# Counting edges per node pair: the copies of the counts moved to ScalarE, the loop laid out in full

## The diff under test

ACT copies all four areas of a half. DVE no longer copies any; its compares for a group wait for the last matmuls of the group two before, by `s_cm[1]` in place of a counter that PE raised. The loops of the three engines over the 22 steps become plain sequences of instructions.

```diff
@@ ScalarE
-                    with act.Fori(0, STEPS) as i:
+                    for i in range(STEPS):
                         for h in range(2):
...
-                            for q, half in ((0, 0), (0, 1), (1, 0)):
+                            for q, half in ((0, 0), (0, 1), (1, 0), (1, 1)):
                                 keep_running(i, h, q, half)
@@ TensorE
-                    pe.sem_inc(s_cs, 2)
...
-                    with pe.Fori(0, STEPS) as i:
+                    for i in range(STEPS):
...
-                                pe.sem_inc(s_cs, 1)
@@ VectorE
-                    def keep_running(i, s):
-
-                        n = dve.value_load(nidx[0:1, bass.ds(i * 4 + s, 1)], min_val=0, max_val=NT - 1)
-                        dve.wait_ge(s_cm[1], i * 4 + s + 1)
-                        v.tensor_copy(running[:, bass.ds(n * NP + HALF, HALF)], PS[:, 3072:3072 + HALF]).then_inc(s_cev[1], 1)
-
-                    def one_hots(i, first):
+                    def one_hots(i):
                         for h in range(2):
                             dve.wait_ge(s_bt, i * 2 + h + 1)
...
-                            if not (first and h == 0):
-                                keep_running(i, 2 * h - 1)
                             for q in range(2):
-                                dve.wait_ge(s_cs, i * 4 + 2 * h + q + 1)
+                                if i * 4 + 2 * h + q >= 2:
+                                    dve.wait_ge(s_cm[1], i * 4 + 2 * h + q - 1)
...
-                    one_hots(0, True)
-                    with dve.Fori(1, STEPS) as i:
-                        one_hots(i, False)
-                    keep_running(STEPS - 1, 3)
+                    for i in range(STEPS):
+                        one_hots(i)
```

More of the change, by code:

```diff
@@ L337, in build @@
         s_soh = sem("s_soh")
-        s_cs = sem("s_cs")
         s_cm = [sem("s_cm0"), sem("s_cm1")]
```

## The program it belongs to

```python
x = x + _L0_gnn_ref(_layernorm(x), edge_attr_2, ..., edge_index)   # 3 rounds, over edges and self loops
x = x + _L0_ffn_ref(_layernorm(x)[None], ...)[0]
x = x + _L1_gnn_ref(_layernorm(x), edge_index, ...)                # 2 rounds
x = x + _L1_ffn_ref(_layernorm(x)[None], ...)[0]
# _L1_gnn_ref, each round, for node pairs joined by an edge:
w = jnp.exp(e - emax[dst])
out = jax.ops.segment_sum(h[src] * alpha[:, :, None], dst, num_segments=n)
```

## Where the time went without the edit

| | us |
|---|---|
| time, median of 3 runs | 4037.03 |
| the runs | 4037.03, 4037.14, 4032.01 |
| the profiled execution's own time | 4032.53 |
| its span in the trace | 4030.7 |
| PE, DVE busy in the span | 3145.7 (78%), 2256.1 (56%) |
| ACT, POOL busy in the span | 1046.9 (26%), 973.5 (24%) |
| mean granted TensorE clock, share of full speed | 0.907 |

### One profiled run, no edit

How to read it: one execution, slowest core, us unless ns; L and a number is a source line. 1 busy time by engine, 2 the same in 40 slices (tenths; PEclk the granted TensorE clock), 3 DMA queues, 4 the chain that set the end, 5 groups by cost and what they waited for, 6 DMA issues and landing times.

```text
span 4030.7 us, 44017 instructions
## 1 busy us (share of the span) xinstructions
PE 3145.7 (78%) x12459; PEld 1772.3 (44%) x12583; DVE 2256.1 (56%) x5144; ACT 1046.9 (26%) x2453; POOL 973.5 (24%) x1360
## 2 busy tenths in 40 slices
PE   5205659996799967999639999978199965997998
PEld 2102325664356643566424444434066424654444
DVE  5207679997799976999820000015666246643233
ACT  0004524443034430344301111103166104640000
POOL 5770016661266612566220000010000000000000
PEclk9658979998899988999859999988599987997999
DMA  3010025442244422444358888851300111000000
GB/s 77 2 16 19 0 77 139 133 131 63 71 127 131 135 70 65 125 133 132 79 192 310 302 312 316 303 211 56 153 1 1 49 47 53 1 29 24 21 31 36
DMA packets 145470, 420.52 MB, mean 104 GB/s; under 512 B 19361, under 2 KB 24200, under 8 KB 144521
## 3 DMA queue, kind: packets, MB, share of 16 engines
q1 hardware_dynamic: 93385, 262.69, 17.8%
q0 software_dynamic: 51760, 152.37, 14.4%
q10 hardware_dynamic: 144, 3.28, 0.2%
HBM read 387.91 MB, written 30.19 MB: 104 GB/s over the span
## 4 chain that ended last, share of the span: by engine, by line
PE 40%; DVE 10%; issue 5%; ACT 3%; DMA 1%; POOL 1%; DVEq 0%; POOLq 0%; SPq 0%; PEldq 0%; ACTq 0%
PE PS L1136 9%; PE PS L1215 6%; PE PS L1152 5%; PE PS L1007 4%; PE PS L1252 3%; PE PS L1259 3%; DVE RO L1766 3%; PE PS L973 3%; ACT RB L922 2%; PE PS L1225 2%; DVE RB L1791 1%; DVE RO L1753 1%; DVE RO L1785 1%; PE PS L974 1%; PE PS L1110 1%
## 5 line engine op out<-in xcount | busy, mean ns | idle before, releaser
L698 POOL DMA_INDIRECT XRT<-xl_d,idxr x423 | 415.6, 982 | 181.4 <-issue 116.4
L1215 PE MATMUL PS<-RA,RB 128*128 128x257 f32 x1600 | 401.0, 396 | 60.4 <-DVE RB L1791 56.9
L973 PE MATMUL PS<-XRT,RO 128*128 x1518 | 419.7, 383 | 25.4 <-DVE RW L1432 9.8
L1007 PE MATMUL PS<-XRT,RW 128*128 128x257 f32 x1692 | 411.6, 384 | 22.1 <-DVE RA L1469 19.4
L1215 PEld LDWEIGHTS PS<-RA,RB 128*128 128x128 f32 x1600 | 289.1, 191 | 172.1 <-DVE RB L1791 100.1
L1007 PEld LDWEIGHTS PS<-XRT,RW 128*128 128x128 f32 x1692 | 314.5, 190 | 88.3 <-issue 17.2
L1435 DVE SCALAR_TENSOR_TENSOR RW<-RW,RB 128x512 f32<-128x512 f32 x528 | 342.3, 685 | 0.0
L1432 DVE TENSOR_TENSOR RW<-PS,XRT 128x512 f32<-128x512 f32 x423 | 281.2, 686 | 12.8 <-PE PS L974 0.5
L1710 DVE TENSOR_TENSOR RA<-XRT,PS 128x512 f32<-128x512 f32 x54 | 37.1, 687 | 415.4 <-ACT XRT L859 415.4
L1469 DVE SCALAR_TENSOR_TENSOR RA<-RA,first,PS 128x514 f32 x264 | 197.3, 747 | 63.8 <-PE PS L1007 63.6
L807 ACT ACTIVATE RW<-RW 128x128 f32<-128x128 f32 x528 | 228.1, 478 | 0.3
(11 more groups left out here) (312 smaller groups left out, 4555.6 us busy)
## 6 DMA issues: line engine op xcount, KB each, us to landing
XRT<-in_L_ffn_w_down SPq DMA_DIRECT2D x27, 2048.0 KB, 12.0
RW<-in_L_ffn_w_gate SPq DMA_DIRECT2D x14, 2048.0 KB, 8.6
RW<-in_L_ffn_w_up SPq DMA_DIRECT2D x14, 2048.0 KB, 13.3
RA<-in_L_ffn_w_gate SPq DMA_DIRECT2D x13, 2048.0 KB, 8.7
RA<-in_L_ffn_w_up SPq DMA_DIRECT2D x13, 2048.0 KB, 13.4
XRT<-m_d SPq DMA_DIRECT2D x16, 640.0 KB, 9.0
RW<-in_L_ffn_W SPq DMA_DIRECT2D x16, 512.0 KB, 4.7
xl_d<-RA SPq DMA_DIRECT2D x6, 1290.0 KB, 6.1
```

Source lines behind the costliest of these rows:

```text
L698: pool.indirect_dma_start(ring[u % (2 * SLOTS)], None, table, bass.IndirectOffsetOnAxis(ap=index, axis=0)).then_inc(s_g[c % SLOTS], 16)
L973: mmul(b, onehots(i, t, 1), xr3f[:, bass.ds(n * (3 * D) + part * D, D)], start=(part == 0), stop=False)
L1007: last = mmul(bank(5 + half, HS), wring[:, t % 4, :], ring[t % (2 * SLOTS)][:, HS * half:HS * half + HS], start=(j == 0), stop=(j == 1))
L1215: last = mmul(bank(4 * (g % 2) + j, C + 1), wts[c % 3][:, j * P:j * P + P], hx4[:, s, h, :], start=(s == 0), stop=(s == NT - 1))
```

## A guess before measuring

The prediction took a PE-DVE handshake, not an engine, to bound the loop. Halves of 4.0 instead of 4.94 us save 44 x 0.94 = 41 us, less some 3 us for the clock: 3999 us, 8 in 10 between 3984 and 4016.

## Measured

The kernel now needs 1.5% less time.

| | before | after |
|---|---|---|
| time, median of 4 runs, us | 4035.40 (4032.01 to 4037.14) | 3976.61 (3973.12 to 3978.34) |
| ratio, 95% interval | | 0.9854 (0.9837 to 0.9871) |
| profiled execution: time, span, us | 4032.53, 4030.7 | 3975.38, 3973.5 |
| DMA of the counts issued, the end of the loop, at us | 544.85 | 485.25 |
| one half of a step, regular stretches, us | 4.94 | 3.70 |

The kernel is 58.8 us faster. Both traces enter the loop at 321 us; the loop ends 59.6 us earlier, and the two spans differ by 57.2 us, so the gain is the loop's and nearly all of it reaches the end.

What follows compares the result with a forecast made beforehand.

Steps and rivals of the forecast that it cites:

- the loops' branches: In the loop over the steps: branches worth next to nothing, as halves with and without one are alike.
- the clock's share: In the loop: some 3 us of gain given back for stretches at the lower TensorE clock, where PE sets the pace.
- What bounded the loop: Each half, PE waits 1.6 us for a one-hot that DVE compares only after waiting for matmuls and copying 0.82 us of counts.
- Which engine comes next: In the loop after the change: ACT becomes busiest, at 158 us or 3.6 us a half; DVE falls to 108 us.
- the handoffs from PE: Two handoffs from PE to ACT in each half add some 0.4 us, an estimate.
- The feared case: Two PSUM halves emptied by ACT alone make matmuls and copies wait for each other: 6.1 us a half, kernel about 4088 us.
- The predicted half of 4.0 us: One half of a loop step, two groups, takes 4.0 us after the change instead of 4.94.
- The busy time of ACT: ACT in the loop: 44 more copies at about 0.67 us each, 128.3 + 29.5 = 158 us.

## Looking back

### Why the time fell by more than predicted

The forecast was 3999 us, 38 us less than before; measured were 3976.6 us, 58.8 us less. The cause of the gain was foreseen. What failed is the price of the loops' branches, put at next to nothing where keeping the loops turned out to cost 10.3 us, and the sign of the clock's share.

**What bounded the loop: right, and the main cause.** The prediction said that PE stood 1.6 us in each half waiting for one-hots that DVE made only after it had waited for PE's last matmul and copied 0.82 us of counts. In the trace of before PE waited so 1.6 and 1.3 us in turn, 60.6 us in 41 waits. DVE's rows ahead of the matmuls that start at 448.96 us:

```profile
447.16 0.83 DVE L1521 CAST XRT<-PS 128x640 f32 x1 [1.57 <-PE PS L1080]
...
447.90 0.54 DVE L1534 TENSOR_SCALAR RW<-RB,Lal 128x1280 bf16<-128x1280 f16 x1
...
448.36 0.55 DVE L1534 TENSOR_SCALAR XRT<-RB,Lal 128x1280 bf16<-128x1280 f16 x1
```

That is the main cause of the gain. With DVE's copy left on DVE and only put behind the first two compares of the half, loops laid out, the kernel took 3962.3 us, 75.0 us less than before; with the loops laid out alone it took 4038.5 us against 4037.3 before. So the place of one copy in DVE's order cost the time. That the copy went to another engine was not what helped: it is one way to clear the place, and here 14.3 us slower than the other.

**Which engine comes next: right.** The prediction made ACT the busiest engine and ACT's copies with the handoffs from PE the length of a half. With ACT's copy of the transposed columns cut in eight pieces a half grew by 0.44 us and the kernel by 19.5 us, 44 times as much. The feared case, matmuls and copies wholly in turn at 6.1 us a half, did not come: PE fills one area while ACT empties the other, and ACT waits once a half, 0.38 us.

**The branches: wrong, and the largest miss.** The prediction gave the loop's branches next to nothing, since the halves with and without one were alike. They were alike on DVE, whose copies followed each other after 4.93 and 4.95 us, but not on ACT (5.45 and 4.42 us from copy to copy) nor on PE. There the transposes and small matmuls of a half took 0.54 us from 446.83 us, and 0.90 us in the next half, behind the branch, from 451.94 us:

```profile
446.83 0.44 PE L1064 MATMUL PS<-cb,RW 128*128 128x128 bf16 x5
...
451.94 0.52 PE L1064 MATMUL PS<-cb,RW 128*128 128x128 bf16 x5
...
452.30 0.54 PE L1068 MATMUL PS<-RW 128*128 x4
```

The wait for DVE behind them was shorter by about as much, 1.3 in place of 1.6 us, and so hid it; laid out alone, the loops indeed gave nothing. Once that wait is gone the form shows: with the copies on ACT and the loops kept the kernel took 3986.9 us, 10.3 us more than with the loops laid out. Its step of two halves takes 7.94 us, that of the changed kernel 7.39. Whether the branches themselves or the addresses worked out from the loop's counter cost more was not separated. The predicted half of 4.0 us is, within 0.03 us, that of the looped kernel (3.97), by luck, as it was meant without a price for branches; the changed kernel has 3.70.

**The busy time of ACT: too large, the same 0.3 us seen from the engine.** The prediction added 44 copies at 0.67 us to 128.3 us of busy time and came to 158 us, 3.6 us a half, with 0.4 us for handoffs. Measured: 154.6 us with the loops kept, 146.3 us laid out, 3.3 us a half and one stop of 0.38 us. The 44 copies added 17.9 us, 0.41 us each. With all copies of a half in one run, the 0.24 us copy is followed after 0.11 us, and the last pair of count copies, 1.34 us long, after 1.24 us. Before, ACT had stood still behind both places. A copy that closes a gap hides the tail of its neighbour, here 0.13 and 0.10 us in each half. The Trainium skill, Perfetto Trace Analysis, section Optimizing Scalar/DVE Operations, says that the access overhead of such an instruction shows about twice in its profiled latency, since the half that waits for the acknowledgement of the write overlaps with the next instruction. The trace agrees in kind: these tails, 0.10 and 0.13 us, are hidden in a run.

**The TensorE clock: wrong in sign.** The prediction gave 3 us back for stretches at the lower clock. In the loop of before, the granted clock was 0.95 in the mean, and from 440 to 443 us it was 0.50, the 1.2 GHz level (the third number from the end):

```profile
440.00:443.00 3.00, 2.69 (x17) 1.60 (x15) 0.79 (x2) 1.08 (x3) 0.00 (x0) 0.50 0.00 0
```

Six of the 22 steps took 10.8 to 10.9 us instead of 9.88, so they cost 6 us. PE had stood still 1.3 to 1.6 us ahead of the count matmuls of each half. In the changed kernel the loop's clock was 0.99, at full speed from 340 us on, and every half from there on took 3.69 or 3.70 us. The Trainium skill, TensorE: Matmul & The Clock Gate, section Loop structure matters more than you think, says that the loop nest decides whether matmuls stay warm. The trace agrees as far as it goes, with 0.95 in the one loop and 0.99 in the other. No run changed the clock alone. That PE's pauses brought it down is not shown; it is inferred from which kernels have the drops: 0.95 and 0.93 in the two where PE waits for DVE's compares, 0.99 in the four where it does not. One of these four, with ACT's copy in pieces, kept 0.99 with a pause of 1.2 us in each half.

The sum: 38 us forecast (4037 less 3999); 44 x 0.30 = 13 us for the shorter half, and 3 + 6 = 9 us for the clock, make 60. The loop ended 59.6 us sooner, and the kernel became 58.8 us faster.

### What to carry to other kernels

When an engine's queue holds a copy that waits for TensorE ahead of work that TensorE waits for, try the order first: here, with the loops laid out, it gave 75.0 us, and moving the copy to another engine 58.8 us, as the copy then weighs on that engine. A cost that a trace shows as nothing may be hidden by the wait that the change removes, so price it again on the engine that sets the pace afterwards. Add up an engine's load by start-to-start intervals of an unbroken run, not by durations: a half of DVE's rows adds to 3.76 us and ran in 3.35.

### What the runs showed of the hardware

- Rows of DVE and ACT overlap when nothing parts them: DVE's copy of 128x640 from PSUM lasts 0.82 us and the next operation starts after 0.74; a compare lasts 0.54 us, and the next starts after 0.46. ACT's copy of 128x512 from PSUM lasts 0.59 us, and the next starts after 0.48.
- With ACT setting the pace, the loop form cost 0.55 us a step of three engines (7.94 against 7.39 us); with PE waiting for DVE it cost nothing that could be measured (ratio 1.0004, 0.9995 to 1.0014, laid out against looped).
- At the 1.2 GHz level eight matmuls of the loop took 2.29 us (granted clock 0.50, from 440 to 443 us) in place of 1.28 at full speed.
